# An S4D, GLU and gated-FFN kernel: the Toeplitz tap table in DRAM gets eight channels innermost and eight copies

**Trace summary.** The page is one execution under the profiler, slowest core; times in us unless marked ns, Lnnn a source line. Parts: engine busy times, 40 slices in busy tenths (PEclk is TensorE's granted clock), DMA queues, the critical chain, the costliest instruction groups (busy, mean ns, idle before and its releaser), DMA issues. The chain is left out here.

```text
span 1943.5 us, 29607 instructions; the slowest of 8 cores (1903.3 to 1943.5 us)
## 1 busy us (share of the span) xinstructions
PE 1532.4 (79%) x10117; PEld 1167.4 (60%) x10117; DVE 1265.0 (65%) x3265; ACT 850.9 (44%) x1852; POOL 533.8 (27%) x669
## 2 busy tenths in 40 slices
PE   3998677556677666477999999999999994387887
PEld 2776555344444433256777777777777773265665
DVE  4888999089062620146766766777677662999985
ACT  5997554346656656442333333333333321132212
POOL 1324555200000000004333444444444441132213
PEclk9998888777777755578999999999999997598988
DMA  3223454557999988789544554555555401799991
GB/s 88 76 72 98 123 132 109 137 134 161 196 213 213 196 199 198 177 203 206 137 131 130 130 131 130 130 131 133 137 136 130 123 21 66 236 303 304 318 323 59
DMA packets 261333, 304.65 MB, mean 157 GB/s; under 512 B 18296, under 2 KB 179320, under 8 KB 261184
## 3 DMA queue, kind: packets, MB, share of 16 engines
q1 hardware_dynamic: 214976, 266.66, 53.5%
q10 hardware_dynamic: 45056, 33.75, 6.2%
q0 software_dynamic: 1152, 2.36, 0.4%
HBM read 266.53 MB, written 103.28 MB: 190 GB/s over the span
## 5 line engine op out<-in xcount | busy, mean ns | idle before, releaser
L1388 POOL TENSOR_TENSOR rstdc<-varc,minus_half 128x1 f32<-128x1 f32 x192 | 153.3, 799 | 876.4 <-DVE varc L1252 876.4
L74 PE MATMUL zp<-g_hi,gw_hi 128*128 128x512 f32 x512 | 208.6, 407 | 30.2 <-DVE gw_lo L1351 26.5
L74 PE MATMUL zp<-g_hi,gw_lo 128*128 128x512 f32 x512 | 204.5, 399 | 0.0
L74 PE MATMUL zp<-g_lo,gw_hi 128*128 128x512 f32 x512 | 204.3, 399 | 0.0
L899 ACT ACTIVATE carry<-states 32x126 f32<-32x126 f32 x512 | 157.5, 308 | 80.6 <-PE yp L823 52.8
L1732 DVE SCALAR_TENSOR_TENSOR mixed<-expert,gate,mixed 128x1024 f32<-128x1024 f32 x112 | 164.3, 1467 | 9.2 <-DMA expert<-tw_d 2.6
L814 PE MATMUL yp<-taps,u 128*64 128x128 f32 x1024 | 124.2, 385 | 53.4 <-DMA taps<-kernel_d 49.5
L961 DVE TENSOR_TENSOR scan_a<-scan_same,states 128x64 f32<-128x64 f32 x248 | 55.7, 225 | 162.1 <-ACT states L859 153.7
L1197 ACT ACTIVATE hp<-hp,gate_bias 128x512 f32<-128x512 f32 x64 | 42.4, 662 | 253.2 <-PE hp L74 253.2
L814 PEld LDWEIGHTS yp<-taps,u 128*64 128x64 f32 x1024 | 79.9, 190 | 87.8 <-DMA taps<-kernel_d 49.8
L1173 ACT ACTIVATE work<-zp,half_bias 128x512 f32<-128x512 f32 x64 | 43.9, 687 | 199.9 <-PE zp L74 199.9
(11 more groups left out here) (262 smaller groups left out, 3998.8 us busy)
## 6 DMA issues: line engine op xcount, KB each, us to landing
expert<-tw_d SPq DMA_DIRECT2D x128, 512.0 KB, 6.2
taps<-kernel_d SPq DMA_DIRECT2D x128, 256.0 KB, 9.7
tw_d<-in_TW1T SPq DMA_DIRECT2D x64, 512.0 KB, 9.2
tw_d<-in_TW2T SPq DMA_DIRECT2D x64, 512.0 KB, 11.0
pg_in<-powers_d SPq DMA_DIRECT2D x128, 128.0 KB, 4.4
pg_out<-powers_d SPq DMA_DIRECT2D x128, 128.0 KB, 8.4
y_d<-y_s ACTq DMA_DIRECT2D x32, 512.0 KB, 11.4
y_t<-y_d SPq DMA_DIRECT2D x64, 256.0 KB, 11.0
```

The source lines that it names most:

```text
L74: done = nc.tensor.matmul(out_, a, b, start=(first and k == 0 and m == 0), stop=(last and k == pairs - 1 and m == 2))
L1388: nc.gpsimd.tensor_tensor(rstdc[:, which, i], varc[:, which, i], s.minus_half[:, :], ALU.pow).then_inc(root[which], 1)
```

**Timings so far.**

- time, median of 3 (us): 1940.0 (1930.54 to 1942.98)
- profiled execution (us): 1945.29, span 1943.5 on the slowest core
- spans of the 8 cores (us): 1903.3 to 1943.5
- busy: PE, DVE, ACT: 79%, 65%, 44%
- pg_in loads and their use: from about 358 us
- first and last matmul on taps (us): 420.8 and 809.1
- taps<-kernel_d: 128 loads of 256 KB, median 9.7 us from issue to landing
- pg_out<-powers_d: 128 loads of 128 KB, 8.4 us
- y_d<-y_s: 32 stores of 512 KB, 11.4 us
- expert<-tw_d (a late stage): 128 loads of 512 KB, 6.2 us

**Computes.**

```python
x_in = layernorm(x) @ in_W.T + in_b                  # 8192 x 512, float32
K = exp(dtA[:, :, None] * arange(L))                  # D = 512 channels, N = 32 states
k = 2.0 * einsum('hn,hnl->hl', Ceff, K).real          # one kernel of L = 8192 taps a channel
y = irfft(rfft(u, 2L) * rfft(k, 2L))[..., :L] + u * D_skip[:, None]   # causal convolution
# then gelu, GLU, out_W, residual, layernorm; then an FFN whose weights are
# W1 + sum_e g_e TW1[e] and W2 + sum_e g_e TW2[e], gelu, residual, layernorm
```

**Modification.** The tap table is laid out as copy, pair of groups, tap, channel: the eight channels of a pair lie side by side, so that a tap is 32 bytes, a row of a pair's Toeplitz tile is one contiguous run of 4 KB, and the next row starts 32 bytes further. Eight copies of the table are kept; partitions 16k to 16k+15 of a tile read copy k. One load brings the tile of a pair (512 KB), in three buffers instead of five of one group. TensorE then reads a channel's tile with a step of eight elements. To write the new layout, four small matmuls for each half batch turn the taps (channels on partitions) so that taps lie on partitions; one store writes copy 0, and a DRAM-to-DRAM DMA writes the other seven. The zeros ahead of the taps are written to all copies. pg_in is loaded a pair at a time.

```diff
-        XR, IR, OR, PAIR, CR, YR, YS = 2, 8, 5, 2, 2, 2, 2
+        XR, IR, OR, TR, PAIR, CR, YR, YS = 2, 8, 5, 3, 2, 2, 2, 2
-        taps = sb("taps", [P, OR, Q, P])
+        taps = sb("taps", [P, TR, P, PAIR * Q])
...
+                def load_taps(n):
+                    if n % PAIRS == 0:
+                        sp.wait_ge(copies_saved, 16 * 2 * (n // PAIRS + 1))
+                        sp.wait_ge(zeros_saved, 16 * COPIES)
+                    if n >= TR:
+                        sp.wait_ge(out_used, (n - TR + 1) * PAIR)
+                    of, rows = s.kernel[0, n], P // COPIES
+                    sp.dma_start(taps[:, n % TR].rearrange("p j c -> p (j c)"),
+                                 bass.AP(of.tensor, of.offset, [[PER_COPY + rows * PAIR * Q, COPIES], [PAIR * Q, rows],
+                                                                [1, P * PAIR * Q]])).then_inc(taps_loaded[n % TR], 16)
...
-                    rows = s.kernel[g * Q:(g + 1) * Q, 0:P]
-                    sp.dma_start(taps[:, g % OR], bass.AP(rows.tensor, rows.offset, [[1, P], [2 * P, Q], [1, P]])
-                                 ).then_inc(taps_loaded[g % OR], 16)
...
-                                                 taps[:, r, q], start=True, stop=False, skip_group_check=True)
+                                                 taps[:, n % TR, :, j * Q + q], start=True, stop=False, skip_group_check=True)
...
+                def turn_taps(n):
+                    half = turns_taps(n) - 1
+                    if half == 0:
+                        pe.wait_ge(pick_made, 1 + QUADS)
+                    pe.wait_ge(taps_skipped, half + 1)
+                    for k in range(QUADS):
+                        at = AT + k * QUADS * Q
+                        last = nc.tensor.matmul(xp[:, n % 2, at:at + QUADS * Q], first_taps[:, k], pick[:, :],
+                                                start=True, stop=True, skip_group_check=True)
+                    last.then_inc(taps_turned, 1)
...
+                    elif part == 3:
+                        act.wait_ge(taps_kept, half + 1)
+                        pairs = PAIRS // 2
+                        to = s.kernel[0, half * pairs:(half + 1) * pairs, P - 1:2 * P - 1].rearrange("n t c -> t n c")
+                        act.dma_start(to, turned_taps.rearrange("t (n c) -> t n c", n=pairs)).then_inc(taps_saved, 16)
+                    elif part == 5:
+                        act.wait_ge(taps_saved, 16 * (half + 1))
+                        if half:
+                            act.wait_ge(copies_saved, 16 * half)
+                        pairs = PAIRS // 2
+                        of = s.kernel[:, half * pairs:(half + 1) * pairs, P - 1:2 * P - 1].rearrange("k n t c -> k n (t c)")
+                        act.dma_start(of[1:COPIES], of[0:1].to_broadcast([COPIES - 1, pairs, P * PAIR * Q])
+                                      ).then_inc(copies_saved, 16)
```

More of the change, by code:

```diff
@@ L39 @@
 FGROUPS = F // PC
+COPIES = 8
+PER_COPY = G // 2 * 4 * P * Q + 1152
 EPS = 1e-5
@@ L694, in convolve @@
         v = sb("v", [P, 2, PAIR, 2, P])
-        taps = sb("taps", [P, OR, Q, P])
+        taps = sb("taps", [P, TR, P, PAIR * Q])
+        pick = sb("pick", [P, QUADS * Q])
         carry = sb("carry", [P, CR, 2, CH, PAIR])
@@ L698, in convolve @@
         first_taps = sb("first_taps", [P, QUADS, P])
-        zeros = y_s[:, 0, 0, 0]
+        zeros = y_s[0:G // PAIR, 0].rearrange("p j i t -> p (j i t)")
+        HALF = QUADS * QUADS * Q
+        turned_taps = first_taps[:, 0, 0:HALF]
+        AT = PAIR * 2 * CH
         scan_a, scan_b = sb("scan_a", [P, 2, BG]), sb("scan_b", [P, 2, BG])
@@ L704, in convolve @@
         yp = ps("yp", [P, YR, 2, 2 * PAIR, P])
-        pg_in_loaded = [sem(f"pg_in_loaded{i}") for i in range(IR)]
+        pg_in_loaded = [sem(f"pg_in_loaded{i}") for i in range(IR // PAIR)]
         pg_out_loaded = [sem(f"pg_out_loaded{i}") for i in range(OR)]
-        taps_loaded = [sem(f"taps_loaded{i}") for i in range(OR)]
+        taps_loaded = [sem(f"taps_loaded{i}") for i in range(TR)]
         taps_cleared, cleared, carry_ready = sem("taps_cleared"), sem("cleared"), sem("carry_ready")
@@ L712, in convolve @@
             sem(n) for n in ("taps_made", "taps_copied", "taps_skipped", "taps_saved", "zeros_saved"))
+        copies_saved = sem("copies_saved")
+        taps_turned, taps_kept, pick_made = sem("taps_turned"), sem("taps_kept"), sem("pick_made")
         scan_op = sem("scan_op")
@@ L721, in convolve, with turns_taps @@
         IN_PAIRS = NBATCH * PAIRS
+        LAST_TURN = IN_PAIRS + 2
+        def turns_taps(n):
+            return max(0, n - 2) // (PAIRS // 2) if n % (PAIRS // 2) == 2 and n <= 2 * NBATCH * PAIRS // 2 + 2 else 0
         with nc.Block() as block:
@@ L725, in _, with load_in @@
             def _(sp):
[L726 to L730, removed]
+                def load_in(n):
+                    if n >= IR // PAIR:
+                        sp.wait_ge(taps_made, (n * PAIR - IR) // QUADS + 1)
+                    i = n % (IR // PAIR)
+                    sp.dma_start(pg_in[:, i * PAIR:(i + 1) * PAIR],
+                                 s.powers[n * PAIR:(n + 1) * PAIR].rearrange("g p m j -> p g m j")
+                                 ).then_inc(pg_in_loaded[i], 16)
+                def load_taps(n):
[8 more added lines that the diff above has]
+                                                                [1, P * PAIR * Q]])).then_inc(taps_loaded[n % TR], 16)
                 def load_out(g):
-                    if g % BG == 0:
-                        sp.wait_ge(taps_saved, 16 * QUADS * 2 * (g // BG + 1))
-                        sp.wait_ge(zeros_saved, 16 * NBATCH)
                     if g >= OR:
@@ L740, in load_out @@
                     sp.dma_start(pg_out[:, g % OR], s.powers[g]).then_inc(pg_out_loaded[g % OR], 16)
-                    rows = s.kernel[g * Q:(g + 1) * Q, 0:P]
-                    sp.dma_start(taps[:, g % OR], bass.AP(rows.tensor, rows.offset, [[1, P], [2 * P, Q], [1, P]])
-                                 ).then_inc(taps_loaded[g % OR], 16)
                 for b_in, b_out in PHASES:
-                    for g in range(BG):
+                    for i in range(PAIRS):
                         if b_out is not None:
-                            load_out(b_out * BG + g)
+                            n = b_out * PAIRS + i
+                            load_taps(n)
+                            for g in range(n * PAIR, (n + 1) * PAIR):
+                                load_out(g)
                         if b_in is not None:
-                            load_in(b_in * BG + g)
+                            load_in(b_in * PAIRS + i)
             @block.tensor
@@ L755, in turn @@
                 def turn(n):
+                    pe.wait_ge(pg_in_loaded[n % (IR // PAIR)], 16 * (n // (IR // PAIR)) + 16)
+                    if n:
+                        pe.wait_ge(v_ready, n)
                     for j in range(PAIR):
                         g = n * PAIR + j
-                        pe.wait_ge(pg_in_loaded[g % IR], 16 * (g // IR) + 16)
-                        if j == 0 and n:
-                            pe.wait_ge(v_ready, n)
                         for m in range(2):
@@ L772, in take_in @@
                         pe.wait_ge(x_kept, n - 1)
+                    if turns_taps(n):
+                        turn_taps(n)
                     for j in range(PAIR):
@@ L809, in give_out @@
                         r, k = g % OR, n % 2 * PAIR + j
-                        pe.wait_ge(taps_loaded[r], 16 * (g // OR) + 16)
+                        pe.wait_ge(taps_loaded[n % TR], 16 * (n // TR) + 16)
                         for pair in range(2):
@@ L840, in _ @@
                             take_in(n)
+                        elif b_out * PAIRS + i + 2 * PAIRS == LAST_TURN:
+                            pe.wait_ge(x_kept, IN_PAIRS)
+                            turn_taps(LAST_TURN)
             @block.scalar
@@ L849, in copy_v, with keep_taps @@
                     nc.scalar.activation(v[:, n % 2], vp[:, :, :, :], ACT.Copy).then_inc(v_ready, 1)
+                def keep_taps(n):
+                    act.wait_ge(taps_turned, turns_taps(n))
+                    nc.scalar.activation(turned_taps, xp[:, n % 2, AT:AT + HALF], ACT.Copy).then_inc(taps_kept, 1)
                 def keep_x(n):
@@ L857, in keep_x @@
                         act.wait_ge(carry_ready, n - XR * PAIRS + 1)
+                    if turns_taps(n):
+                        keep_taps(n)
                     for m in range(2):
@@ L871, in save_taps @@
                         if half:
-                            act.wait_ge(taps_saved, 16 * QUADS * half)
+                            act.wait_ge(taps_saved, 16 * half)
                         nc.scalar.activation(first_taps[:, :, 1:P], kp[:, :, 0:P - 1], ACT.Copy).then_inc(taps_copied, 1)
@@ L909, in keep_y @@
                     elif k == 0:
```

(18 more changed lines are left out.)

**Effect.** The edit hardly moved the run time (+0.48%).

The changed kernel takes 1946.75 us (median; 1941.04 to 2025.51), the kernel before, timed beside it, 1938.63 us (1922.5 to 2022.44). The ratio is 1.0048, 95% interval 1.0031 to 1.0064: half a per cent slower, about 9 us. Runs that a lower granted clock on one die disturbed are in these ranges of all runs and left out of the ratio.

What follows compares the result with a forecast made beforehand. The prediction took DMA engines to set the pace: taps on eight engines, 0.7 us more a pair, 45 us over 64 pairs, perhaps 20 after slack. It forecast 1955 us, range 1898 to 1992, without a written-out sum.

Steps and rivals of the forecast that it cites:

- the likeliest of the three: For the whole kernel: chance 0.44 for slower by over 1%, 0.30 for faster by over 1%, 0.26 for within 1%.
- The step on the engines: Taps load: with eight copies as the source's first dimension, likelier than not spread over eight engines only, the other eight idle.
- The price of that step: Taps load, per pair: about 2.5 us of all sixteen engines before, 1.6 as 4 KB runs on sixteen, 3.2 on eight.
- The step from there to time: Give-out phases: 0.7 us more a pair, 45 us over 64 pairs if everything waits, perhaps 20 after slack (engines 12% idle).
- The strongest way to the other side: Taps load and TensorE: all sixteen engines share the load and strided reads are free; then 1895 us; faster by over 1%: 0.30.
- Copies and zeros: Some 4 MB at 200 GB/s, 20 us of DMA time, mostly in the in-only phases, where the engines are not full.
- Strided reads: TensorE's reads of taps with a step of eight elements may cost something more; no size given.

**Why the prediction was right in its direction and range, and where its steps missed.**

**The outcome.** Forecast: slower as the likeliest of the three, 1955 us, range 1898 to 1992. Measured: 1946.75 us, 0.48% slower. So the time lies in the range, but the move is within the 1% band, which had 0.26, the least of the three chances. The direction is partly luck: the stretch in which the time was to be lost became shorter, and what was lost at its start stood in the forecast at nothing.

**The main cause.** The time hardly moved because the order of dimensions in the source of the taps load gives back what the 4 KB runs from eight copies save. With the same bytes, copies and runs, but sixteen row blocks outermost instead of the eight copies, the kernel took 1895.5 us, a ratio of 0.9756 to the kernel before; the change as made ends at 1.0048, 57 us above that. A DMA packet here is one run, and the records of the packets tell how many are under way. With the copies outermost hardly more than eight taps packets are under way at once and the DMA share is 0.72; in the other order up to eighteen, at a share of 1.

How much of this is the number of engines is only bounded. That edit also changed which row comes from which copy: partition p reads copy p mod 8. With each load cut in two halves, this same assignment and eight outermost, it was hardly more than eight again, and the kernel took 1929.1 us; with two halves and sixteen outermost, from four copies at a time, it took 1914.0. So in halved loads sixteen engines are worth about 11 us by the ratios (15 by the medians), and more if reading from four copies instead of eight costs something. How the 57 us divide in one load stays open. The new assignment and the halving together brought 22 us on eight engines: if all of that is the assignment, the engines have 35 us of the 57; if all of it is the halving, they have the whole 57; if halving costs time, they have less than 35.

The start of the stage, 8.3 us late behind the zeros, works the other way from the stretch between the first and the last matmul that uses carries, 359.4 us before and 350.0 after. These two nearly cancel; the 9 us by which the timed runs are slower are not located in the traces beyond that.

**The step on the engines.** The prediction said that the load would more likely be spread over eight engines. That held, as far as counts can show it. The Trainium skill, page "DMA: Bandwidth & Descriptors", section "Why a DMA increments its semaphore by 16 and not by 1", says that the count of engines is the largest up to sixteen that divides the sizes of the slowest dimension on both sides. The traces agree in the layouts of the changed kernel: seldom more than eight at once with an outermost eight, 17 or 18 with 16 or 128, seldom more than seven in the DMA that writes the seven other copies. With the source rows of the kernel before written as eight blocks of sixteen there were still 17; but those blocks follow one another without a gap and can be taken as 128 rows. No record names an engine.

**The price of that step.** It took 2.5 us a pair of groups before, 1.6 on sixteen engines and 3.2 on eight. The mean time of a taps packet gives 46.8 engine-us over sixteen, 2.9 us, before (1024 packets of 45.7 ns); 28.6 over eight, 3.6 us, after (128 of 223.3 ns); 35.2 over sixteen, 2.2 us, with sixteen row blocks outermost (128 of 274.8 ns). All three were too small, the one on sixteen engines most: 4 KB in 274.8 ns is 15 GB/s an engine, not the 20 of the last stage's loads. The differences came out closer than the terms: 0.65 us more on eight where 0.7 was forecast, and 0.73 less on sixteen where it was 0.9.

**The step from there to time missed.** The prediction expected some 20 us more in the stretch that gives out. It became 9.4 us shorter (359.4 to 350.0 us; in one more execution of each kind it was 360.4 us with the kernel before's source rows written as eight blocks of sixteen, 0.2% slower, and 354.5 us with TensorE reading neighbouring elements in the changed kernel). The slack was underrated: on the eight engines, taps at 3.6 us and the other packets of a pair at 1.9 (256 of pg_out at 63 ns and 512 of y at 29 ns, over sixteen engines) make 5.5 us, and 350.0 us over 64 pairs is 5.5 us as well; before, it was 4.7 us of engine time in 5.6. So the added 0.65 us on those eight engines fitted into time that the engines had been idle, and TensorE's wait for taps fell, from 49.5 to 34.1 us. Why it became shorter and not only as long is open: the change also holds taps for six groups ahead and not five, and this was not tried alone. The strongest way to the other side was given as all sixteen engines and 1895 us; with sixteen row blocks outermost the kernel took 1895.5. That the two agree to the microsecond is chance, as the saving of engine time in a pair was 0.73 us and not 0.9.

**Copies and zeros.** The prediction put their 4 MB in phases where the engines are not full and gave them no price in time. The zeros took the start of the stage instead: 2.08 MB beside the first pg_in loads, a wait of TensorE of 4.7 to 7.1 us on the eight cores and a half-speed restart behind it, the first scan and the first matmul that uses carries both 8.3 us late. With the zeros written only after the first batch's loads were used, the kernel took 1942.1 us, 4.6 us less than the changed kernel by the medians and 9 us by the ratios; at a ratio of 1.0003 (0.9983 to 1.0023) no slowdown is left that can be told from none.

**Strided reads.** The prediction left them open. The shortest taps matmul grew from 269 to 393 ns, and with reads of neighbouring elements the kernel took 1948.5 us, no less: off the path while DMA sets the pace.

**What to carry to other kernels.**

When an access pattern is laid out for long runs, look at its outermost dimension as well: try the order that puts sixteen or a multiple there, and read from the mean DMA share whether all engines work. Waits on loads at a share of 0.72 pointed here to a queue on half of the engines, not to a full DMA. And ask what runs beside a one-off write: 2 MB of zeros at the head of a stage delayed a scan on which the whole stage waited, and one wait on a later semaphore took away most of that delay.

**What was not expected of the hardware.**

- The time of a 4 KB read depends on how many rows share a source: 389 ns from one copy, where neighbouring rows start 32 bytes apart, 275 ns from eight copies on the same sixteen engines, 303 ns from four at a time (in loads of half the size). Why is not shown; the runs show only that spreading the rows over copies was worth 66 us, more than the long runs by themselves (reading from one copy was slower than the 512-byte runs, a ratio of 1.0098 with the zeros and the copies still written).
- Packets are quicker on fewer engines. With the same assignment of rows to the eight copies one takes 211 ns on eight engines (loads halved) and 275 on sixteen, so that a pair's taps take 3.4 us on half of the engines against 2.2 on all, and not twice as long. In the changed kernel, with blocks of sixteen rows from one copy, it is 223 ns and 3.6 us.
- The longer strided matmuls went with a higher granted clock: over the eight cores 0.67 to 0.78 from 640 to 725 us and 0.72 to 0.78 from 725 to 812 us, against 0.60 to 0.66 and 0.52 to 0.66 with plain reads at the same pace.
- In the changed kernel ScalarE waited 13.4 us for a store of 32 KB in pieces of 32 bytes (the one that writes the turned taps to copy 0), and TensorE stood still behind it for 13.49 us from 426 us. The first scan was still running then; what this wait costs was not tried alone.
